# A four-layer graph network on one core: normalisations on ScalarE, a split linear unit, 1/sum by logarithm and exponential, new orders

**Profiler page.** The page is one execution under the profiler, slowest core; times in us unless marked ns, Lnnn a source line. Parts: engine busy times, 40 slices in busy tenths (PEclk is TensorE's granted clock), DMA queues, the critical chain, the costliest instruction groups (busy, mean ns, idle before and its releaser), DMA issues. The chain is left out here.

```text
span 2750.5 us, 48975 instructions
## 1 busy us (share of the span) xinstructions
PE 2431.5 (88%) x18308; PEld 1852.3 (67%) x18308; DVE 1981.7 (72%) x5474; ACT 1079.0 (39%) x2017; POOL 762.8 (28%) x640
## 2 busy tenths in 40 slices
PE   3789899898989989899898989989898998989976
PEld 3376767667676766767677676766767676676764
DVE  3877776868677686776868677686867768778563
ACT  1235244343524434353343524434352443525331
POOL 1032323223232231423223232231423223232231
PEclk9799999999999999999999999999999999999988
DMA  6000000000000000000000000000000000000000
GB/s 178 9 16 1 8 17 9 16 1 9 17 9 17 9 16 1 9 17 9 16 1 24 2 8 17 8 17 1 8 17 9 17 9 9 2 16 2 1 9 8
DMA packets 30633, 38.92 MB, mean 14 GB/s; under 512 B 2625, under 2 KB 24001, under 8 KB 30401
## 3 DMA queue, kind: packets, MB, share of 16 engines
q1 hardware_dynamic: 30400, 35.79, 4.3%
HBM read 25.30 MB, written 8.39 MB: 12 GB/s over the span
## 5 line engine op out<-in xcount | busy, mean ns | idle before, releaser
L519 POOL TENSOR_TENSOR exp_b<-exp_b,edge_t 128x512 int32<-128x512 int32 x320 | 403.2, 1286 | 1101.5 <-ACT exp_b L911 1101.5
L658 PE MATMUL bank<-vals_b,exp_b 128*128 128x257 f32 x2560 | 586.6, 384 | 6.2 <-POOL exp_b L519 6.0
L658 PEld LDWEIGHTS bank<-vals_b,exp_b 128*128 128x128 f32 x2560 | 477.6, 191 | 82.4 <-issue 9.3
L1190 DVE CUSTOM_DVE_ANT_0 bank<-bank,edge_bias 128x512 f32<-128x512 f32 x512 | 335.7, 728 | 50.6 <-PE bank L676 50.4
L1001 ACT ACTIVATE h_sb<-bank,rden_g_b 128x256 f32<-128x256 f32 x320 | 152.2, 476 | 481.8 <-DVE rden_g_b L1353 422.3
L945 ACT ACTIVATE exp_a<-bank 128x512 f32<-128x512 f32 x512 | 264.5, 605 | 83.2 <-PE bank L734 81.8
L1159 DVE CUSTOM_DVE_ANT_0 picked<-bank,edge_bias 128x512 bf16<-128x512 f32 x384 | 241.9, 687 | 29.3 <-PE bank L628 25.4
L892 ACT ACTIVATE vals_b<-bank 128x512 f32<-128x512 f32 (+2 forms) x224 | 106.7, 487 | 384.8 <-PE bank L602 214.0
L911 ACT ACTIVATE exp_b<-exp_b,vals_b 128x512 f32<-128x512 f32 x320 | 220.6, 731 | 53.4 <-DVE exp_b L1177 50.5
L602 PE MATMUL bank<-wh_hi,xu_hi 128*128 128x256 f32 (+1 forms) x512 | 163.7, 320 | 82.7 <-DVE xu_lo L1109 68.4
L854 PE MATMUL bank<-wo_sb,ht_all 128*128 128x260 f32 x1024 | 231.2, 384 | 0.8 <-ACT ht_all L892 0.8
(11 more groups left out here) (174 smaller groups left out, 4551.7 us busy)
## 6 DMA issues: line engine op xcount, KB each, us to landing
x_t<-in_x_t SPq DMA_DIRECT2D x16, 512.0 KB, 4.3
xa<-in_x SPq DMA_DIRECT2D x16, 512.0 KB, 3.9
out<-h_sb SPq DMA_DIRECT2D x16, 512.0 KB, 5.2
edge_tiles<-xb SPq DMA_DIRECT2D x16, 128.0 KB, 5.8
exp_b<-in_adj SPq DMA_DIRECT2D x1, 1024.0 KB, 7.7
edge_t<-in_adj_t SPq DMA_DIRECT2D x1, 1024.0 KB, 9.9
wo_sb<-in_L_gnn_W_out SPq DMA_DIRECT2D x1, 1024.0 KB, 8.1
ht_all<-in_L_gnn_W_heads SPq DMA_DIRECT2D x8, 128.0 KB, 5.0
```

The source lines that it names most:

```text
L519: pool.tensor_tensor(high_exp(idx, j).bitcast(I32), high_exp(idx, j).bitcast(I32), edge_t[:, j, :], ALU.mult)\
L658: last = pe.matmul(bank(key)[:, i * width:(i + 1) * width], high_exp(idx, c)[:, t * P:(t + 1) * P], vals[:, c, 0:width], start=c == 0, sto ...
L1190: dve.tensor_tensor_reduce(bank(key)[:], bank(key)[:], edge_bias[:, t, :], 1.0, START_MAX, ALU.add, ALU.max, max_c[:, g, t, hh:hh + 1]).th ...
```

**Starting point.**

| | before |
|---|---|
| time, median of 3 (lowest to highest) | 2753.84 us (2751.87 to 2754.62) |
| the profiled execution: time, span | 2752.33 us, 2750.5 us |
| TensorE busy | 2431.5 us, 88% |
| VectorE busy | 1981.7 us, 72% |
| ScalarE busy | 1079.0 us, 39% |
| GpSimd busy | 762.8 us, 28% |
| 470 to 630 us: TensorE, VectorE, ScalarE busy | 145.50, 119.51, 66.27 us of 160 |
| granted TensorE clock, mean | 0.956 |

**Computes.**

```python
x = _layernorm(x + _L0(x, adj))   # graph attention, 1 head of 128; its output beside h
x = _layernorm(x + _L1(x, adj))   # masked attention, 8 heads of 32, output projection
x = _layernorm(x + _L2(x, adj))   # deg * (x Wi' + b) + adj @ (x Wj')
x = _layernorm(x + _L3(x, adj))   # 4 attention heads of 256, elu; an output head, elu;
                                  # feed-forward, layernorm with gamma and beta
def _layernorm(x, axis=-1, eps=1e-05):
    m = jnp.mean(x, axis=axis, keepdims=True)
    v = jnp.var(x, axis=axis, keepdims=True)
    return (x - m) / jnp.sqrt(v + eps)
```

**Modification.** The normalisations 0, 1, 2 and 4 go from VectorE, as (x - mean) * rstd, to ScalarE, as x * rstd + shift; VectorE still makes shift = -mean * rstd, four columns at once. Normalisation 3 (gamma and beta) stays. In the second layer, 1/sum of the softmax was one reciprocal on VectorE; it is now exp(-ln(sum)), two instructions on ScalarE, and a table set with both functions is loaded ahead. In the fourth layer VectorE did a tile's 1/sum and its linear unit in one phase; the linear unit is now a phase of its own, one tile later, and holds its bank until then. All four orders are new.

```diff
 TURNS = {
-    "tensor": ("t2 p b t b m2 b2 m2 b2 m b m b3 m b m2 b3 m2 s b p a4 ...
-    "vector": ("t3 p b2 t b2 m3 b m b m b m b m b4 m2 b m b m2 b s a2 ...
-    "scalar": ("b2 t b t m b m b m p b m2 b2 m b m b t b5 s m s a m3 ...
-    "gpsimd": ("t s b t a3 m t a2 b a s a b3 a2 b s t a3 m2 b m3 b2 m ...
+    "tensor": ("m b2 m b2 t m t b2 p2 m b m b m2 b2 t b m b s m b m b a ...
+    "vector": ("m b2 m p b2 t m b t b m b m t b3 m b m b m s t m2 a m a ...
+    "scalar": ("b3 m b2 m2 b m b2 p2 m2 b2 t m b2 m3 s t2 m b s t b a2 ...
+    "gpsimd": ("m b m a s t m a t a3 b m a t m b m a m b3 a b a b p m p ...
 }
...
-            phases["att"] += [("a3", h, t) for t in range(T)] + [("ht", h, k) for k in range(KF)]
+            for t in range(T):
+                phases["att"] += [("a3", h, t)] + ([("el", h, t - 1)] if t else [])
+            phases["att"] += [("el", h, T - 1)] + [("ht", h, k) for k in range(KF)]
...
+        for h in range(H3 + 1):
+            for t in range(T):
+                held_until["a3", h, t] = ("el", h, t)
...
         @block.scalar
         def _(act):
+            act.preload_act_table_set("natural_log_exp_and_others")
...
+            def norm(b, n, s, src, dst, name, key, needed=()):
+                for count in highest(b, sig.value("shift_" + s, n), sig.value("rstd_" + s, n), *needed):
+                    act.wait_ge(*count)
+                for t in range(T):
+                    act.activation(dst[:, t, :], src[:, t, :], ACT.Identity, scale=row[s]["rstd"][:, t:t + 1],
+                                   bias=row[s]["shift"][:, t:t + 1]).then_inc(sig.raised(name, key(t)), 1)
...
+                def one_over_sums(g):
+                    for count in highest(b, product_of(("sum", g)), *[product_of(f"w{j}", -1) for j in range(2)],
+                                         sig.value("norm_2", T - 1, -1)):
+                        act.wait_ge(*count)
+                    act.activation(o_t[:, g, :], bank(("sum", g))[:], ACT.Ln).then_inc(emptied(("sum", g)), 1)
+                    act.wait_ge(*after(b, moved(("sum", g))))
+                    act.activation(o_t[:, g, :], o_t[:, g, :], ACT.Exp, scale=-1.0).then_inc(sig.raised("one_over_sums", g), 1)
...
         @block.vector
-            def norm(b, n, s, src, dst, name, key):
-                dve.wait_ge(*after(b, sig.value("rstd_" + s, n)))
-                for t in range(T):
-                    dve.tensor_scalar(dst[:, t, :], src[:, t, :], mv[s][:, t, 0:1], row[s]["rstd"][:, t:t + 1], ALU.subtract,
-                                      ALU.mult).then_inc(sig.raised(name, key(t)), 1)
+            def norm_shift(b, n, s):
+                for count in highest(b, sig.value("rstd_" + s, n), sig.value("mean_var_" + s, (n, T - 1))):
+                    dve.wait_ge(*count)
+                dve.scalar_tensor_tensor(row[s]["shift"][:], mv[s][:, :, 0], -1.0, row[s]["rstd"][:], ALU.mult, ALU.mult)\
+                   .then_inc(sig.raised("shift_" + s, n), 1)
...
                 def weighted(g):
-                    dve.wait_ge(*after(b, product_of(("sum", g))))
-                    dve.reciprocal(o_t[:, g, :], bank(("sum", g))[:]).then_inc(emptied(("sum", g)), 1)
-                    for count in highest(b, moved(("sum", g)), product_of(("o", g))):
+                    for count in highest(b, sig.value("one_over_sums", g), product_of(("o", g))):
...
                         one_over_sum(h, t)
-                        elu(h, t)
+                        if t:
+                            yield "el", h, t - 1
+                            elu(h, t - 1)
+                    yield "el", h, T - 1
+                    elu(h, T - 1)
```

More of the change, by code:

```diff
@@ L170, in gat_mix_program @@
         picked = sb("picked", [P, 2, N], BF16)
-        row = {s: {n: sb(n + "_" + s, [P, T]) for n in ("g_max", "z_max", "m_max", "rden_g", "var_eps", "rstd")}
+        row = {s: {n: sb(n + "_" + s, [P, T]) for n in ("g_max", "z_max", "m_max", "rden_g", "var_eps", "rstd", "shift")}
                for s in "ab"}
@@ L934, in mid_stream @@
             def mid_stream(b):
+                yield "norm0"
+                norm(b, 0, "a", xa, xa, "norm_a", lambda t: (0, t))
                 yield "x1"
@@ L958, in mid_stream @@
                             exps1(g, t, p)
+                    yield "on", g
+                    one_over_sums(g)
+                yield "norm1"
+                norm(b, 1, "a", xa, xa, "norm_a", lambda t: (1, t))
                 yield "x2"
@@ L964, in mid_stream @@
                     high(b, f"mj{j}", flat2(m_hi, j))
+                yield "norm2"
+                norm(b, 2, "a", sums3, xb, "norm_2", lambda t: t, [sig.value("with_beta", 1, -1)])
             def second_stream(b):
@@ L1017, in att_stream, with tail_stream @@
                     drain(b, f"f{m}", fs_t[:, m, :], ACT.Relu, bias=fb1_c[:, m:m + 1])
+            def tail_stream(b):
+                yield "norm4"
+                norm(b, 4, "b", h_sb, h_sb, "norm_b", lambda t: (4, t))
             both("scalar", {"pre": pre_stream, "mid": mid_stream, "second": second_stream, "back": back_stream,
-                  "att": att_stream}, begin)
+                  "att": att_stream, "tail": tail_stream}, begin)
         @block.vector
@@ L1232, in mid_stream @@
                 yield "norm0"
-                norm(b, 0, "a", xa, xa, "norm_a", lambda t: (0, t))
+                norm_shift(b, 0, "a")
                 yield "x1"
@@ L1277, in mid_stream @@
                 yield "norm1"
-                norm(b, 1, "a", xa, xa, "norm_a", lambda t: (1, t))
+                norm_shift(b, 1, "a")
                 yield "x2"
@@ L1309, in mid_stream @@
                 yield "norm2"
-                for count in earlier(b, sig.value("with_beta", 1, -1)):
-                    dve.wait_ge(*count)
-                norm(b, 2, "a", sums3, xb, "norm_2", lambda t: t)
+                norm_shift(b, 2, "a")
             def second_stream(b):
@@ L1393, in tail_stream @@
                 yield "norm4"
-                norm(b, 4, "b", h_sb, h_sb, "norm_b", lambda t: (4, t))
+                norm_shift(b, 4, "b")
             both("vector", {"pre": pre_stream, "mid": mid_stream, "second": second_stream, "back": back_stream,
```

**Effect.** Change in run time: -4.7%.

The changed kernel took 2623.14 us (median of 4, 2615.07 to 2633.94) against 2753.77 us before: ratio 0.9529, 95% interval 0.9494 to 0.9564, or 130.6 us less.

What follows compares the result with a forecast made beforehand. The prediction took TensorE to bound the kernel, so only its waits could be won. Its terms, 32 - 8 + 45, about 70 us, gave 2684 us, range 2620 to 2760.

Steps and rivals of the forecast that it cites:

- Only TensorE's waits can be won: TensorE, busy 88% of the span, can gain only its waits: about 14.5 us a batch item, some 220 us in all.
- The third normalisation gets 2 us shorter, which takes 32 us off the wait on xu_lo: Before the transposes leading to xu_lo: 4 x 1052 ns become about 4 x 476 ns plus a shift, in fifteen waits.
- The normalisations into xa get longer, a loss of 8 us: Normalisations into xa, 4 x 409 ns on VectorE, get about 0.5 us longer on ScalarE, losing some 8 us.
- An earlier VectorE is worth some 45 us elsewhere, a third of the waits on it that are left: VectorE comes earlier to everything else that TensorE awaits: an estimated 45 us gained.
- The new orders as the way to slower, 3 us more an item: Normalisations queue behind ScalarE's waiting exponentials and four new orders fit real durations worse: about 2802 us; slower given 0.16.
- A normalisation on ScalarE costs 476 ns, by the linear unit's exponential: ScalarE's 256 added normalisations, priced by its 128x256 exponential at 476 ns, take 122 us; at 39% busy it has room.

**Why the forecast had the direction right and the gain too small.**

The forecast was 2684 us, 70 us less than before, with a range of 2620 to 2760. The measured 2623.14 us lie 3 us inside its lower end, by a gain of nearly twice the size, most of it from a term that the sum did not have: that the range still held it is luck.

The main cause: the new orders take away TensorE's two large waits (in the kernel before 68.4 us on xu_lo, the low part of the third transpose, and 52.7 us on the normalised xa), and the shorter operations let these orders run without new ones; the full gain needs both. In the old orders the new operations gave 43.6 us (2711.45 against 2755.0 us); the new orders with the old operations lost 158.1 us (2912.88 against 2754.81 us); both together gained 130.6 us. With the old operations the new orders already had the waits on xu_lo and xa at 8.6 and 3.7 us, but TensorE then waited 203.5 us at four other places (for o_t, max_c and top_f); in the changed kernel these are 23.2 us. From 2711.45 to 2623.14 us the orders are worth 88.3 us, and most of that is the two waits: 93.7 us with the new operations in the old orders, 17.6 us in the changed kernel.

- *Only TensorE's waits can be won.* Mostly so: 103.8 of the 129.2 us between the two traces. The other 25.4 us are busy time, for which the sum had no term. It goes with the waits: behind the long ones TensorE ran at a lower granted clock, in the item shown here. In this view of the kernel before (window, its length, TensorE busy us and instructions, granted clock, DMA share, GB/s) the clock is at or near half, 1.2 of 2.4 GHz, in the stretches behind the wait on xu_lo and behind the one on xa:

```profile
322.40:328.00 5.60, 1.26 (x12) 1.00 0.00 1
328.00:332.40 4.40, 3.63 (x19) 0.61 0.00 0
332.40:336.90 4.50, 1.04 (x7) 0.87 0.00 0
336.90:342.00 5.10, 5.10 (x28) 0.50 0.00 0
```

  In the changed kernel the same stretch of an item ran at full clock:

```profile
309.00:313.00 4.00, 3.58 (x33) 1.00 0.00 0
313.00:321.00 8.00, 6.46 (x57) 1.00 0.21 59
```

  The mean granted clock of the whole span rose from 0.956 to 0.966, and the busy time times this clock is the same in both kernels, 2324 us.
- *The third normalisation gets 2 us shorter, which takes 32 us off the wait on xu_lo.* This was the wrong reading of a right row. The wait fell by 59.8 us, but with the normalisations alone put back on VectorE (2644.06 us) it stayed at 9.5 us. In the kernel before, xu_hi was ready and VectorE was doing 5 us of the tail's normalisations, which its order put ahead of xu_lo. With only the beginning of VectorE's order changed there, and every operation as before, the wait was down to 19.8 us (though the kernel took 2805.07 us, since others grew). The row named the instruction that came last, xu_lo, and the timeline shows what VectorE did instead. For the normalised xb itself, which the forecast put on this path, TensorE hardly waited in the kernel before:

```profile
PE bank L596 <- DVE xb L1129: 5.5, 3, 4.0
```

  With the new operations in the old orders the wait on xu_lo fell by only 18.5 us; which of them did that was not isolated.
- *The normalisations into xa get longer, a loss of 8 us.* The length was as said or worse (4 x 589 ns against 4 x 409 ns), but the wait fell from 52.7 to 9.0 us. With the new operations in the old orders it was still 43.8 us, so the orders took it away, and not the beginning of VectorE's by itself: where that alone was changed, the statistics of the first layer came ahead of the tail's normalisations and the wait stayed at 50.8 us. TensorE's own order changed too. In the kernel before it went from the products of xu_lo straight to the transposes of xa; in the changed kernel it first has other products (L703, 1.96 us) and the transposes of g_r and f_part, which meanwhile wait for VectorE in their turn (18.7 and 12.1 us in all, 9.5 and 6.2 us before). The transposes of xa, first in the kernel before, then in the changed one:

```profile
336.86 2.20 PE L596 MATMUL bank<-ident_r,xa 128*128 128x128 f32 x8 [3.46 <-DVE xa L1129]
```

```profile
319.86 2.07 ACT L933 ACTIVATE xa<-xa,shift_a,rstd_a 128x256 f32<-128x256 f32 x4 [3.08 <-DVE shift_a L1164]
...
320.61 0.73 PE L601 MATMUL bank<-ident_r,xa 128*128 128x128 f32 x2
```

  How much of this wait TensorE's order takes away by itself was not measured.
- *An earlier VectorE is worth some 45 us elsewhere, a third of the waits on it that are left.* The size does not follow from the rows: the waits on VectorE were 207.9 us, so that a third of what the first two terms leave is 61 us. And here the sum had the wrong form. In the old orders the whole set of operations gave 43.6 us. In the new ones the reciprocal's move alone is worth 109.7 us (2732.85 us with it back on VectorE) and the split of the linear unit 139.7 us (2762.81 us with it in one piece), because the new orders count on VectorE being free at those places; the normalisations, 158.4 of the 265.7 us taken off VectorE, are worth 20.9 us.
- *The new orders as the way to slower, 3 us more an item.* The step that failed: the forecast took the orders for a risk only and gave them no term on the gain side, where they are worth 88.3 us once the operations are short. The risk itself is real: the same orders with the old operations are 158.1 us slower.
- *A normalisation on ScalarE costs 476 ns, by the linear unit's exponential.* It took 587 to 590 ns. The exponential has one operand that is a column of 128 values (its scale), the normalisation two (scale and bias); no run here separates the operands from the function. The Trainium skill, page "ScalarE: Activation LUTs", section "What ACT_TABLE_LOAD costs", gives about 93 ns for each such operand and 280 ns + 0.833 ns per column with one. An estimate from these figures for 256 columns is 586 ns with two, and the trace agrees; with one it is 493 ns, against 476 ns measured.

That the new orders could not be had with fewer of the new operations, by other placements, was not tried, and of the four new orders only the beginning of VectorE's was run by itself.

**What to carry to other kernels.**

When the bound engine waits for an instruction, look in the timeline at what the producer did while the input of that instruction was already there. If it worked on something else, its order makes the wait; here shorter operations in the old orders took only 27.4 of 121.1 us off the two waits. Where every engine has a fixed order, operations and orders are one design: price a change of both neither by the operations alone nor by the orders alone. A single engine's order, moved alone, can pass the wait on to the next hand-over, as here, where the kernel became 50 us slower. An operation that is long or stalls on a busy in-order engine (here a 3.3 us reciprocal, a 0.7 us wait for a partner) costs also what stands behind it.

**What the runs showed of the hardware that was not expected.**

The same 128x256 normalisation on VectorE, SBUF to SBUF, took 0.40 us alone and mostly 1.28 us or more beside a GpSimd instruction on SBUF tiles. The timeline of the kernel before, one item with such a neighbour, then one without:

```profile
314.01 3.82 POOL L519 TENSOR_TENSOR exp_a<-exp_a,edge_t 128x512 int32<-128x512 int32 x3
314.15 4.15 DVE L1129 TENSOR_SCALAR xb<-o_t,mv_a,rstd_a 128x256 f32<-128x256 f32 x4 [2.22 <-POOL rstd_a L507]
```

```profile
2605.07 1.38 DVE L1129 TENSOR_SCALAR xb<-o_t,mv_a,rstd_a 128x256 f32<-128x256 f32 x4 [2.29 <-POOL rstd_a L507]
```

Four took 4.15 us beside three GpSimd instructions of 1.27 us each, and 1.38 us by themselves: three of the four went about one to one with the neighbour's, the shortest took 0.40 us. The Trainium skill, page "SBUF — State Buffer", section "SBUF: two separate sides", says that a GpSimd instruction and a VectorE instruction in a two-port mode (or one with two SBUF inputs) contend for a shared port pair, which one of them holds for its whole instruction. The times agree with such turns; in which mode this instruction ran, no run here shows. On ScalarE the same instruction took 585 to 601 ns in all its 64 instances.

The reciprocal of 128x512 values took 3352 ns on VectorE, and a product of the same shape, also with one operand in PSUM, 692 ns. The logarithm and the exponential took 603 and 629 ns on ScalarE, and the whole run showed one table load of 1283 ns. The Trainium skill, page "ScalarE: Activation LUTs", section "Table sets: the hidden batching unit", says that the set `natural_log_exp_and_others` holds both, so that no switch falls between them; the single load agrees.
